# Down weights behind up products, and layer 0 opened by the query-key product

## The diff under test

The six transfers of the down weights each wait, besides, until as many `up` products are done as stand ahead of them in the list: 1, 4, 7, 10, 13, 16. Layer 0 begins with `m`: the key weights are read in two column pieces of 512 and the query weights in four of 256, each with a semaphore of its own, and `m` takes its 16 pieces in the order in which the columns come. The value weights come last, and the eight tiles of `v0` move behind the first `g` chunks; the loads and norms of the tiles are placed among `m`, `g` and `v0`. Some semaphores are shared that were single before (biases and mixing factors; the transposes of tiles 28 to 31; two tallies).

```diff
+M_ORDER = ([(dc, half) for half in range(2) for dc in range(4)]
+           + [(dc, half) for dc in range(4, 8) for half in range(2)])
...
     def layer0(self):
         self.put("open")
         for T in range(3):
             self.load_xa(T)
         self.put("l0_load")
-        for T in range(8):
-            self.prep(T)
-            self.tick(4.4)
-            if T >= 3:
-                self.first_v(T - 3)
-        for T in range(5, 8):
-            self.tick(4.4)
-            self.first_v(T)
-        self.drain()
-        self.put("bqk")
         for n in range(16):
+            if n == 8:
+                self.put("bqk")
+            if n % 3 == 0:
+                self.prep(n // 3)
             self.put("m", n)
-            if n % 4 == 0:
-                self.prep(8 + n // 4)
             self.tick(8 * U)
         self.put("mb")
         for oc in range(8):
+            if oc % 4 == 0:
+                self.prep(6 + oc // 4)
             self.g_chunk(0, oc)
         self.w_col(0)
+        for T in range(8):
+            if T % 2 == 0:
+                self.prep(8 + T // 2)
+            self.first_v(T)
+        self.until("v0_bias", 7)
...
         elif step == "m":
             n, = k
-            dc, half = divmod(n, 2)
+            dc, half = M_ORDER[n]
             b = n % 4
-            pe.wait_ge(S_.l0_w["wqT"], 16)
-            pe.wait_ge(S_.l0_w["wkT"], 16)
-            if n < 4:
-                pe.wait_ge(S_.v0_bias, 7 + b // 2)
-            elif n % 2:
+            pe.wait_ge(S_.l0_wq[dc // 2], 16)
+            pe.wait_ge(S_.l0_wk[half], 16)
+            if n >= 4 and n % 2:
                 pe.wait_ge(S_.m_act, (n - 4) // 2 + 1)
-            else:
+            elif n >= 4:
                 pe.wait_ge(S_.m_dve, (n - 4) // 2 + 1)
...
         elif step == "l0_load":
-            for nm, src, dst in (("wv", W["l0_wv"], M.wv0), ("wqT", W["l0_wqT"], M.wqT), ("wkT", W["l0_wkT"], M.wkT)):
-                e.dma_start(out=dst[:].rearrange("p (c d) -> p c d", d=D),
-                            in_=src.rearrange("(c p) d -> p c d", p=128)).then_inc(S_.l0_w[nm], 16)
+            wk = lambda h: (M.wkT[:].rearrange("p (c d) -> p c d", d=D)[:, :, h * 512:(h + 1) * 512],
+                            W["l0_wkT"].rearrange("(c p) d -> p c d", p=128)[:, :, h * 512:(h + 1) * 512])
+            wq = lambda i: (M.wqT[:].rearrange("p (c d) -> p c d", d=D)[:, :, i * 256:(i + 1) * 256],
+                            W["l0_wqT"].rearrange("(c p) d -> p c d", p=128)[:, :, i * 256:(i + 1) * 256])
+            for h in range(2):
+                dst, src = wk(h)
+                e.dma_start(out=dst, in_=src).then_inc(S_.l0_wk[h], 16)
+                for i in range(2 * h, 2 * h + 2):
+                    dst, src = wq(i)
+                    e.dma_start(out=dst, in_=src).then_inc(S_.l0_wq[i], 16)
+            e.dma_start(out=M.wv0[:].rearrange("p (c d) -> p c d", d=D),
+                        in_=W["l0_wv"].rearrange("(c p) d -> p c d", p=128)).then_inc(S_.l0_wv, 16)
...
         elif step == "wd_load":
             c, = k
             g.wait_ge(S_.r, n_half(31))
             g.wait_ge(S_.qk, n_qk(7, False, 3))
+            g.wait_ge(S_.up, 3 * c + 1)
             e.dma_start(out=M.wd[:, c * 4 * D:(c + 1) * 4 * D],
                         in_=W["f1_wd"][:, c * 4 * D:(c + 1) * 4 * D]).then_inc(S_.wd_in, 16)
```

More of the change, by code:

```diff
@@ L61, in __init__ @@
         some = lambda name, n: [one(f"{name}{i}") for i in range(n)]
-        self.mu, self.l0_bias = one("mu"), one("l0_bias")
-        self.l0_w = {"wv": one("l0_wv"), "wqT": one("l0_wqT"), "wkT": one("l0_wkT")}
+        self.small_in = one("small_in")
+        self.l0_wv, self.l0_wq, self.l0_wk = one("l0_wv"), some("l0_wq", 4), some("l0_wk", 2)
         self.w = {nm: one("w_" + nm) for nm in ("fk", "fv", "fr", "wv", "wq", "wk")}
@@ L84, in __init__ @@
         self.d_agg, self.d_fac = one("d_agg"), one("d_fac")
-        self.normed, self.turned, self.c_turned = one("normed"), one("turned"), some("c_turned", 4)
+        self.normed, self.turned, self.c_turned = one("normed"), one("turned"), some("c_turned", 2)
         self.flip_act, self.flip_dve = one("flip_act"), one("flip_dve")
@@ L112, in __init__ @@
         self.d_norm, self.z = one("d_norm"), one("z")
-        self.t_parts, self.t_var, self.t_pow, self.t_by = (
-            Tally(nc, "parts"), Tally(nc, "var"), Tally(nc, "pow"), Tally(nc, "by"))
+        self.t_parts, self.t_var, self.t_pow = Tally(nc, "parts"), Tally(nc, "var"), Tally(nc, "pow")
         self.t_dve, self.t_pool = Tally(nc, "dve_step"), Tally(nc, "pool_step")
@@ L281, in factors @@
     if by is not None:
-        sems.t_by.on(nc.gpsimd.tensor_tensor(c(14), c(15), by, op=ALU.mult))
-        g.wait_ge(sems.t_by.sem, sems.t_by.n)
+        sems.t_pow.on(nc.gpsimd.tensor_tensor(c(14), c(15), by, op=ALU.mult))
+        g.wait_ge(sems.t_pow.sem, sems.t_pow.n)
         scale = c(14)
@@ L409, in turned @@
     if n >= 92:
-        w.wait_ge(sems.c_turned[T - 28], 16)
+        w.wait_ge(sems.c_turned[T % 2], 16 * ((T - 28) // 2 + 1))
     elif n < 8:
@@ L580, in first_v @@
         self.after(3.6, lambda: self.put("v0_bias", T))
+        self.tick(16 * U)
     def layer0(self):
@@ L1087, in pe_program @@
             b = T % 3 if T < 8 else 2
-            pe.wait_ge(S_.l0_w["wv"], 16)
+            pe.wait_ge(S_.l0_wv, 16)
             turned(pe, S_, P, "a", T)
-            if T == 8:
+            if T < 2:
+                pe.wait_ge(S_.m_act, 8)
+                pe.wait_ge(S_.m_dve, 8)
+            elif T == 2:
+                pe.wait_ge(S_.g_ev, 8)
+            elif T == 8:
                 pe.wait_ge(S_.g_ev, 24)
-            elif T > 8 or T >= 3:
+            else:
                 pe.wait_ge(S_.v0_bias, T if T > 8 else T - 2)
@@ L1137, in pe_program @@
             pe.wait_ge(S_.uw, 1)
-            pe.wait_ge(S_.v0_bias, 8)
+            if G:
+                pe.wait_ge(S_.v0_bias, 8)
             pe.wait_ge(S_.m_act, 8)
@@ L1163, in pe_program @@
             ncols = (i + 1) * 128
-            pe.wait_ge(S_.m_act, 8)
-            pe.wait_ge(S_.m_dve, 8)
+            pe.wait_ge(S_.v0_bias, 8)
             if T:
@@ L1379, in act_program @@
             if n >= 94:
-                act.wait_ge(S_.c_turned[n - 94], 16)
+                act.wait_ge(S_.c_turned[n % 2], 16)
             elif n >= 2:
@@ L1647, in dve_program @@
             v.wait_ge(S_.v0, T + 1)
-            v.wait_ge(S_.l0_bias, 32)
+            v.wait_ge(S_.small_in, 48)
             if T >= 8:
@@ L1709, in dve_program @@
             which, G, c = k
-            v.wait_ge(S_.mu, 16)
+            v.wait_ge(S_.small_in, 48)
             turned(v, S_, P, "b", 4 * G + 3)
@@ L2021, in sp_program @@
         if step == "open":
-            go(out=M.mu[:], in_=W["f0_mu"]).then_inc(S_.mu, 16)
+            go(out=M.mu[:], in_=W["f0_mu"]).then_inc(S_.small_in, 16)
         elif step == "l0_load":
-            go(out=M.bqk[:], in_=W["l0_bqk"]).then_inc(S_.l0_bias, 16)
-            go(out=M.bvb[:], in_=W["l0_bvb"]).then_inc(S_.l0_bias, 16)
+            go(out=M.bqk[:], in_=W["l0_bqk"]).then_inc(S_.small_in, 16)
+            go(out=M.bvb[:], in_=W["l0_bvb"]).then_inc(S_.small_in, 16)
         elif step == "xa":
@@ L2061, in sp_program @@
                 dst = M.h2[:].rearrange("p (c s) -> p c s", s=TG)[:, :, T % 4 * 128:(T % 4 + 1) * 128]
-                nc.sync.dma_start_transpose(out=dst, in_=M.h[n % 2][:]).then_inc(S_.c_turned[T - 28], 16)
+                nc.sync.dma_start_transpose(out=dst, in_=M.h[n % 2][:]).then_inc(S_.c_turned[T % 2], 16)
         elif step in ("v1", "nv"):
```

## What the kernel has to compute

```python
# ln: layer norm over the last axis; x: 16 x 2048 x 1024, f32
x = x + ln(attn0(ln(x)))     # one head of width 1024, softmax(tril(Q K^T)/32) @ column of V
x = x + ln(ffn0(ln(x)))      # token shift, sigmoid(xr Wr) * (relu(xk Wk)^2 Wv)
x = x + ln(attn1(ln(x)))     # 16 heads of width 64, gelu, output weights, plus its input
x = x + ln(ffn1(ln(x)))      # silu(x Wg) * (x Wu), then Wd; width 3072, int32 weights
```

```python
Q = X @ Wq + bq; K = X @ Wk + bk; V = X @ Wv + bv
S_ = jnp.tril(einsum('bqd,bkd->bqk', Q, K)) / 32
out = einsum('bqk,bql->bql', softmax(S_, axis=2), V)   # row sums of A times V
```

## Where the time went without the edit

| what | value |
| --- | --- |
| median | 3235.77 us |
| fastest | 3232.70 us |
| profiled execution | 3243.91 us |
| span of its slowest core | 3242.9 us |
| spans of the other cores | 3217.4 to 3235.6 us |
| PE (TensorE) busy | 2906.9 us, 90% of the span |
| ACT (ScalarE) busy | 1843.7 us, 57% |
| DVE (VectorE) busy | 1262.8 us, 39% |
| POOL (GpSimd) busy | 672.9 us, 21% |
| DMA traffic | 436.48 MB, 135 GB/s |

### Profiler output for the unedited kernel

How to read it: one execution, slowest core, us unless ns; L and a number is a source line. 1 busy time by engine, 2 the same in 40 slices (tenths; PEclk the granted TensorE clock), 3 DMA queues, 4 the chain that set the end, 5 groups by cost and what they waited for, 6 DMA issues and landing times.

```text
span 3242.9 us, 59780 instructions; the slowest of 8 cores (3217.4 to 3242.9 us)
## 1 busy us (share of the span) xinstructions
PE 2906.9 (90%) x21094; PEld 1350.5 (42%) x21478; DVE 1262.8 (39%) x2260; ACT 1843.7 (57%) x1948; POOL 672.9 (21%) x1160
## 2 busy tenths in 40 slices
PE   6899998899999988864989989999999999999898
PEld 3444444344444433332434434444444444444333
DVE  3455677556566543231322222232232232222331
ACT  2344433333333358773777768768778778778411
POOL 1244536212333211020021020030030020110301
PEclk9999999999999999987999999999999999999878
DMA  7344758444544342727445444544454354453332
GB/s 163 111 150 128 173 126 161 118 111 132 132 113 109 95 142 85 179 91 163 147 121 163 151 130 161 156 127 147 138 148 160 123 163 140 130 167 118 111 123 78
DMA packets 264948, 436.48 MB, mean 135 GB/s; under 512 B 122064, under 2 KB 146640, under 8 KB 263504
## 3 DMA queue, kind: packets, MB, share of 16 engines
q1 hardware_dynamic: 251952, 392.78, 39.4%
q0 software_dynamic: 12704, 39.85, 8.1%
HBM read 361.25 MB, written 105.91 MB: 144 GB/s over the span
## 4 chain that ended last, share of the span: by engine, by line
PE 72%; DVE 7%; ACT 6%; issue 6%; DMA 5%; POOL 3%; SPq 1%; DVEq 0%; ACTq 0%; POOLq 0%
PE ps L1345 10%; PE ps L1352 10%; PE ps L1061 10%; PE ps L1363 8%; PE ps L1309 8%; PE ps L1054 7%; PE p_t L1325 5%; PE p_n L1325 3%; PE ps L1172 3%; ACT c_pt L1507 3%; PE ps L1096 2%; PE p_n L1054 2%; DMA c_h<-c_h 1%; DMA c_x<-s_x 1%; DMA r_xa<-s_x 1%
## 5 line engine op out<-in xcount | busy, mean ns | idle before, releaser
L1507 ACT ACTIVATE c_pt<-ps,negm 128x1024 bf16<-128x1024 f32 x1024 | 1080.4, 1111 | 207.7 <-PE ps L1311 207.5
L1309 PE MATMUL ps<-c_q,c_k 64*128 64x512 bf16 x1024 | 324.1, 387 | 116.4 <-ACT c_pt L1507 114.5
L1345 PE MATMUL ps<-c_h,c_wg 128*128 128x512 bf16 x1461 | 358.7, 388 | 54.8 <-DMA c_h<-c_h 50.6
L1363 PE MATMUL ps<-c_wd,c_hh 128*128 128x512 bf16 x1481 | 367.5, 401 | 14.5 <-DVE c_hh L1864 8.2
L1352 PE MATMUL ps<-c_h,c_wu 128*128 128x512 bf16 x1445 | 352.7, 386 | 5.2
L1851 DVE SCALAR_TENSOR_TENSOR c_th<-c_th,ps 128x512 f32<-128x512 f32 x192 | 131.9, 687 | 523.0 <-ACT c_th L1551 523.0
L1311 PE MATMUL ps<-c_q,c_k 64*128 64x512 bf16 x1024 | 326.1, 389 | 0.0
L1325 PE MATMUL p_t<-c_v,c_pt 128*128 128x65 bf16 x4096 | 281.6, 197 | 0.0
L276 POOL TENSOR_SCALAR c_pof<-c_pof 128x1 f32<-128x1 f32 x32 | 6.1, 190 | 1316.7 <-DVE c_pof L271 1316.7
L1325 PE MATMUL p_n<-c_v,c_pt 128*128 128x65 bf16 x4096 | 275.9, 195 | 0.0
L1325 PEld LDWEIGHTS p_t<-c_v,c_pt 128*128 128x128 bf16 x4096 | 188.6, 99 | 194.9 <-issue 194.6
(11 more groups left out here) (209 smaller groups left out, 4095.1 us busy)
## 6 DMA issues: line engine op xcount, KB each, us to landing
c_wg<-s_wg SPq DMA_DIRECT2D x192, 256.0 KB, 2.7
c_wu<-s_wu SPq DMA_DIRECT2D x192, 256.0 KB, 3.3
c_v<-s_v SPq DMA_DIRECT2D x64, 576.0 KB, 5.8
s_x<-r_xt SPq DMA_DIRECT2D x64, 512.0 KB, 4.1
c_k<-s_k SPq DMA_DIRECT2D x64, 512.0 KB, 4.5
r_xa<-x SPq DMA_DIRECT2D x32, 512.0 KB, 4.9
r_xt<-x SPq DMA_DIRECT2D x32, 512.0 KB, 3.9
r_xa<-s_x SPq DMA_DIRECT2D x32, 512.0 KB, 5.0
```

The source lines that it names most:

```text
L1309: mm(bank[:, 0:512], k_[0:64, tc * 128:(tc + 1) * 128], q_[0:64, :], start=True, stop=True, tile_position=(0, 0))
L1345: ins = mm(M.ab[0], M.wg[n % NW][:, dc * 128:(dc + 1) * 128], M.h3[:, dc * TG:(dc + 1) * TG], start=(dc == 0), stop=(dc == DC - 1))
L1363: ins = mm(M.ab[b], M.hh[:, hc * TG + T % 4 * 128: hc * TG + (T % 4 + 1) * 128], M.wd[:, hc * D + half * 512: hc * D + (half + 1) * 512], ...
L1507: do(M.pt[n % 4][:], M.pair[n % 2], AF.Exp, bias=M.negm[:, at:at + 1]).then_inc(S_.exp, 1)
```

## Timing with the edit

Faster: a run takes 1.1% less time than it did.

| what | before | after |
| --- | --- | --- |
| median | 3234.23 us | 3196.05 us |
| fastest | 3231.79 us | 3191.30 us |
| ratio, 95% interval | | 0.9889 [0.9857, 0.9922] |
| median span of the two dies' cores | 3228.0 and 3230.8 us | 3192.3 and 3192.1 us |

Executions in which one die ran at a lower clock are left out of all ratios; the profile of the first experiment was taken in such an execution, so only its wait is read.

The account below looks back on a forecast made before the run. It took two stretches to matter, the last layer's first gate products and the program's start, where TensorE, running in order, waits for transfers. Savings of 35 + 1 - 3 + 9 = 42 us gave 3193 us, range 3168 to 3215.

Parts of the forecast that it names:

- the start: Opening of layer 0: query and key weights there near 46 us, scores near 105 instead of 116.6, counted as 9 us saved.
- the transposes: Start of the last layer's gate products: unhindered transpose estimated at 5 us instead of 40.3, so 35 us saved.
- the spread pieces: Down pieces going out one by one during 24 gate and up pairs: 3 us lost for gate weights a piece delays.
- the slow start after the pause: Last layer's first gate products, 3.19 us for 7 only after the pause: about 1 us more saved.
- The way to slower: Narrow pieces land so late, and down weights hold up gate weights so often, that 60 us come back: 3255 us.

Follow-up runs that it names:

- the first experiment: The kernel before with one wait added, so each down-weight piece waits for its own up product: 0.9907 [0.9867, 0.9948], 30 us less [17, 43].

## Afterwards

### Why the prediction was right

The prediction gave 3193 us, from 42 us saved; the kernel took 3196.05 us, 38 less by the medians and 36 [25, 46] by the ratio. The main cause is the one that it named: before the change, six transfers of down weights stood beside the transposes of the last normed rows, and TensorE waited 49.0 us for those rows (median of eight cores); with each piece behind its own up product it waits 11.8 us, 37 us less. With that one wait added to the kernel before, the pause fell to 11.9 us and the time by 30 us [17, 43]; with everything of the change but that wait, the pause was 52.3 us on the slowest core and the time the same (0.9996 [0.9982, 1.0009]). That the total came so near is in part luck: the 9 us counted for the start are not in the time, while the transposes gave some 2 us more than was counted and the spread pieces cost 1 us less.

**The transposes: 35 us saved, by an estimate of 5 us for an unhindered one, and 1 us for the slow start after the pause.** The 35 are right, the 1 is not. The transpose on the chain took 5.36 us after and 40.34 before; over the cores it took 4.7 to 6.1 us and 39.4 to 46.0, and the wait fell by 37 us. The 5 us matched the transpose on the chain, beside another tile's load; the median of all 32 transposes is 3.1 us. The slow start was not saved, it only moved: on the profiled core, behind the short wait of 11.6 us, the first eight gate products took 3.57 us, and behind the long one before 3.57 us as well on the six cores with all eight recorded (3.19 for seven on the other two). And the 22.9 us in which the prediction saw the two transposes land are the median of two unlike ones: the first went out at 1456.92 us, ahead of the pieces, and took 5.4 us, the second took 40.3.

**Why the transposes were held up.** The six pieces have waits that end long before (the last product that they wait for ran near 1394 us); they went out at 1459.6 to 1462.4 us because GpSimd runs its list in order and they stand behind the last normalisation factors, the same factors that ScalarE needs for the rows to be transposed. The chain of the kernel before (start us, us, what) has the last factor step and ScalarE's, and the down weights by tile have the issues and their landing (us, shortest, median, longest):

```profile
1459.08 0.27 POOL c_pre L285
...
1459.54 1.25 ACT c_h L1545
```

```profile
L2012 POOL DMA_DIRECT2D c_wd<-f_wd x6: 535/562/653, 1459.6 to 1462.4; - x6
...
DMA to landing us min/median/max: 12.1/26.5/38.6
```

So the burst started 1.2 to 1.3 us before the transpose did, on every core, by the order of the list and not by chance. Within the stretch from 1455 to 1505 us of the kernel before:

```profile
DMA packets 3841, 9.65 MB, mean 193 GB/s; under 512 B 2304, under 2 KB 2432, under 8 KB 3072
...
q0 software_dynamic: 864, 6.29, 71.1%
```

The down pieces (q0, GpSimd's queue) are 864 packets with 6.29 MB, about 7.3 KB each; 2304 packets have under 512 B, and the two transposes are the only issues there that can account for most of them, some 1000 each. The transpose landed at 1460.86 + 40.34 = 1501.2 us, the last piece at about 1462.4 + 38.6 = 1501.0. With only the last three pieces held back the slowest transpose took 23.9 us where the slowest of the three other pieces took 23.1: the transposes ended with the last piece in both. How the two queues shared the engines, the packets between 1466 and 1498 us of the kernel before show (queue, kind: packets, MB, share of the 16 engines; q1 is SyncE's queue, with the transposes):

```profile
q0 software_dynamic: 751, 5.50, 97.9%
q1 hardware_dynamic: 753, 0.21, 12.3%
```

The engines took as many packets of one queue as of the other, though those of the pieces carry 26 times the bytes. So each small packet of the transpose stood behind a large one, and a transpose of some 1000 packets could not be through before the 864 of the pieces. The Trainium skill, "DMA: Bandwidth & Descriptors", section "Queues, rings and completion order", says that each engine takes turns between its queues packet by packet. The trace agrees, with 751 packets against 753; how many packets an engine takes in one turn, the counts do not show.

**The spread pieces: 3 us lost to gate weights that a piece delays.** Right in size, though the wait fell on up weights: from the first gate to the first down product the kernel after takes 132.5 us, before 130.6, and TensorE waits up to 4.7 us for up weights. That it is so small is due to the spreading. With all six pieces behind the first up product the wait for up weights was 14.3 to 18.7 us, and half of the gain was gone (0.9943 [0.9925, 0.9961]).

**The start: 9 us saved.** The prediction let the query and key weights land near 46 us, the query-key products, their biases and the first `g` chunks end at 76, and eight value tiles add 28, so that the scores began near 105 instead of 116.6. This is the term that was mis-sized: the new opening gave 3.7 us at the first scores of layer 0 (median of the cores), 2.5 us at its last ones, and nothing that the time shows (0.9996). On the profiled core of the kernel after the last query piece had landed by 42.1 us, sooner than counted, but the `g` chunks ended at 80.2 us and not at 76, and from there to the scores it took 32 us and not 28. TensorE does start earlier, at 24.19 instead of 33.42 us on the profiled cores, since the product of query and key weights needs a first piece of each and not a whole weight, and it waited only 1.2 us for a later piece. Of these 9.2 us, 4.8 went back on the way to the first scores: the stretch is 87.96 us long instead of 83.17. Three more tile transposes lie inside it (96 matmuls of 7.3 us instead of 72 of 5.5, 1.8 us), which were done before while TensorE had nothing else; and idle time rose from 83.17 - 80.79 = 2.4 to 87.96 - 82.76 = 5.2 us, 2.1 of it a wait for the bias step of the last value tile, which now stands right ahead of the scores. The prediction put neither into its sum; it took the products' times as they were. Its 29.42 us for the first weight are the transfer's time on the chain: TensorE itself stood still for the value weights for 12.4 us.

**The way to slower** that the prediction named, narrow pieces landing so late that 60 us come back, did not occur: the query and key pieces landed 17.0 to 33.6 us after their issue, and the spread pieces cost 1.9 us.

### What to carry to other kernels

Where an engine waits once for a small transfer that is quick elsewhere in the same run (here 40.3 against a median of 3.1 us), look at what was issued just before it on another queue, and hold that back by a semaphore of work that comes later. Spread what is held back over the work that follows: a burst that is only moved stands in front of the next loads instead, which cost half of the gain here. Work that was done during an idle start is not free once the start is filled: count it again in the new order. And follow a gain at one point to the end: 3.7 us at the first scores of layer 0 were 2.5 at its last, and none that the time shows.

### What the runs showed of the hardware

A transpose by DMA beside a burst of large transfers ended when the burst ended: 40.3 us beside six pieces, 23.9 beside three, 3.1 in the median. Over the cores the transpose beside six took 39.4 to 46.0 us.

While two DMA queues had work, the engines took as many packets of one as of the other, whatever their size: 751 and 753 packets with 5.50 and 0.21 MB (1466 to 1498 us of the kernel before, pieces and transposes), and 673 and 671 with 4.86 and 1.24 MB (1496 to 1530 us with all six pieces behind the first up product, pieces and plain loads).

Plain loads of 256 KB are held up too. With all six pieces behind the first up product they landed after 16.3 and 20.8 us in the median, against 2.9 and 3.7 in the kernel after. One that was issued at 1491.1 us landed after 20.8 us, ahead of the burst's end at about 1489.4 + 44.7 = 1534.1 us; one that was issued at 1502.5 landed after 32.0 us, with it.
